# A dynamic-time-warping wave on VectorE: 55 of 70 side subtractions move to TensorE in the walk back, and the minimum goes ahead of the boundary shuffle

### What is the reference?

```python
def _align_one(small, large):                 # small: 1024 context rows, large: tokens of x
    D = _pairwise_euclidean(small, large)
    R = _dtw_cost(D)                          # r = d + min(up, left, diag)
    i_idx, j_idx, valid = _backtrack(R, T_small, T_large)   # argmin(diag, up, left), from the end
    contrib = small[i_idx] * valid[:, None]
    return zeros((T_large, d)).at[j_idx].add(contrib)

x = x + tanh(g_xattn[0]) * xattn0(ctx_1024, layernorm(x))   # vmap of _align_one
x = x + tanh(g_ffn[0]) * soft_moe(layernorm(x))             # dispatch, 512-wide MLP, combine
x = x + tanh(g_xattn[1]) * xattn1(layernorm(x), ctx_1024)
x = x + tanh(g_ffn[1]) * top2_moe(layernorm(x))             # 8 experts, hidden width 512
```

### What does the change do?

For steps 0 to 54 the side subtraction leaves the wave on VectorE. In the wave TensorE makes only the exit differences of these groups, which ScalarE stores; in a new loop behind the wave TensorE makes the side differences, then the tied exits and the weights, group by group from the latest down, while VectorE walks. Steps 55 to 69 keep the old way, the last of them with its exit test and its weights on VectorE. In each wave step the minimum comes first and the shuffle second, and the scan waits for both. Further: the squares of unit 6 are made by ScalarE, the last unit's transposes go to other banks and squares are summed earlier, the slot norms move from the walk's first step to its fifth and sixth, token transposes ahead of the experts move inside the first hidden product with one keep-warm group less, and the last expert's bias is added before the last but one expert's sum.

```diff
+    NORMS_AT = 4
+    GM = 11
+    S_MID = DG * GM
@@ scalar
+            def squares_side(h):
+                ...
+                a.activation(squares[0:N, SQ_SIDE % 2, h, :, :], ctx_v[0:N, 2 * q + h, TC * t:TC * t + TC, :],
+                             ACT.Square).then_inc(sq_side, 1)
...
+                    if m < GM:
+                        a.activation(exit_d[:, s0:s1, 1:R], spread(Z_BANKS[m % 2], s1 - s0), ACT.Copy).then_inc(exit_up, 1)
...
+            def late_side(k):
+                ...
+                a.activation(side_r[:, ring(s0):ring(s0) + DG, :], spread(A_BANKS[k % 2], DG), ACT.Sign,
+                             bias=tiny[:, 0:1]).then_inc(side_up, 1)
+            def late_exit(k):
+                ...
+                a.activation(up_r[:, ring(s0):ring(s0) + DG, :], spread(T_BANKS[k % 2], DG), ACT.Sign).then_inc(tied_up, 1)
+            def late_weights(k):
+                ...
+                a.activation(move_w[:, s0:s1, 1:R], spread(W_BANKS[k % 2], DG), ACT.Copy, bias=-EXIT).then_inc(weigh_up, 1)
@@ tensor
+            def late_sides(k):
+                ...
+                T.matmul(spread(A_BANKS[k % 2], DG), ident[:, :], cost[:, s0:s1, 1:R], start=True, stop=False)
+                T.matmul(spread(A_BANKS[k % 2], DG), neg_i[:, :], cost[:, s0:s1, 0:N],
+                         start=False, stop=True).then_inc(side_ps, 1)
+            def late_tied(k):      # two bf16 matmuls of 500 columns
+                ...
+            def late_weighed(k):   # three bf16 matmuls of 500 columns
+                ...
+            for k in range(GM + 2):
+                if k < GM:
+                    late_sides(k)
+                if 1 <= k <= GM:
+                    late_tied(k - 1)
+                if k >= 2:
+                    late_weighed(k - 2)
@@ vector, wave
-                v.stream_shuffle(cost[:, s + 1, 0:1], cost[:, s, N:R], from_above)
+                if s == STEPS - 1:
+                    side(s)
                 if s % DG == 0 and s >= 3 * DG:
                     dve.wait_ge(exit_ps, s // DG - 2)
                 v.tensor_tensor(least(s, s + 1)[:, 0, :], cost[:, s, 1:R], cost[:, s, 0:N], ALU.min).then_inc(wave_m, 1)
+                v.stream_shuffle(cost[:, s + 1, 0:1], cost[:, s, N:R], from_above).then_inc(edge_up, 1)
...
                 dve.wait_ge(wave_m, s + 1)
+                dve.wait_ge(edge_up, s + 1)
                 v.tensor_tensor_scan(cost[:, s + 1, 1:R], least(s, s + 1)[:, 0, :], cost[:, s + 1, 1:R],
                                      cost[:, s + 1, 0:1], ALU.min, ALU.add).then_inc(wave_r, 1)
-                ring_free(s)
-                side(s)
+                if S_MID <= s < STEPS - 1:
+                    side(s)
...
-                if u == UN:
-                    dve.wait_ge(prod_ps, UN)
+                if u == UN - 1:
                     wave_step(0)
...
+            v.tensor_tensor(last_gap, cost[:, STEPS, 0:N], least(STEPS - 1, STEPS)[:, 0, :], ALU.subtract).then_inc(last_z, 1)
+            dve.wait_ge(tie_up, 1)
+            dve.wait_ge(last_z, 1)
+            v.tensor_tensor(last_gap, last_gap, up_r[:, ring(STEPS - 1), :], ALU.is_lt).then_inc(last_z, 1)
@@ vector, experts
+                if e == E - 2:
+                    ...
+                    v.scalar_tensor_tensor(tokens(acc_t), wt_b[:, E - 1, :].rearrange("p (b s) -> p b s", b=B), b2_t[:, E - 1:E],
+                                           tokens(acc_t), ALU.mult, ALU.add).then_inc(acc_up, 1)
...
-            v.scalar_tensor_tensor(tokens(acc_t), wt_b[:, E - 1, :].rearrange("p (b s) -> p b s", b=B), b2_t[:, E - 1:E],
-                                   tokens(acc_t), ALU.mult, ALU.add).then_inc(acc_up, 1)
```

More of the change, by code:

```diff
@@ L67, in gated_stack @@
     EARLY_AT = 7
+    SQ_SIDE = 6
     assert DG * EARLY <= 2 * TC and DG <= TC
     ND = len(DSPANS)
-    SPANS = [(DG * n, DG * n + DG) for n in range(STEPS // DG - 1)] + [(STEPS - DG, STEPS - 2), (STEPS - 2, STEPS)]
+    SPANS = [(DG * n, DG * n + DG) for n in range(STEPS // DG - 1)] + [(STEPS - DG, STEPS - 1), (STEPS - 1, STEPS)]
     NSP = len(SPANS)
@@ L74, in gated_stack @@
     SLOTS_AT = 7
+    NORMS_AT = 4
+    GM = 11
+    S_MID = DG * GM
+    NWG = NSP - 1 - GM
     EXIT = 16384.0
     TIE = 2.0 ** -60
+    AWAY = -32768.0
     RING = 6
@@ L259, in gated_stack @@
         wave_r = sem("wave_r")
+        edge_up = sem("edge_up")
         gap_up = sem("gap_up")
@@ L263, in gated_stack @@
         exit_up = sem("exit_up")
+        side_ps = sem("side_ps")
+        side_up = sem("side_up")
+        tied_ps = sem("tied_ps")
+        tied_up = sem("tied_up")
         weigh_ps = sem("weigh_ps")
@@ L266, in gated_stack @@
         own_side = sem("own_side")
+        last_z = sem("last_z")
+        last_w = sem("last_w")
+        tie_up = sem("tie_up")
+        last_ps = sem("last_ps")
         scaled_i_up = sem("scaled_i_up")
@@ L367, in diagonal, with turn_bank @@
                            ap=[list(base.ap[0]), [LPB * STEPS, 2], [STEPS + 1, c1 - c0], [1, S]])
-        CT_BANKS, PROD_BANKS, TURN_BANKS = (0, 1, 2), (3, 4), (5, 6)
+        CT_BANKS, PROD_BANKS = (0, 1, 2), (3, 4)
+        def turn_bank(u, k):
+            return k if u == UN - 1 else 5 + k
         SMALL_ALL = 16 * 9
         CONSTS = 6
-        SIGN_LAG, EXIT_LAG, WEIGH_LAG = 3, 4, 5
+        SIGN_LAG, EXIT_LAG, WEIGH_LAG = 3, 4, 4
         Z_BANKS, W_BANKS = (3, 4), (6, 7)
+        LAST_BANK = Z_BANKS[(NSP - 1) % 2]
+        A_BANKS, T_BANKS = (1, 2), (4, 3)
         def hidden_bank(n):
@@ L421, in _ @@
             sp.dma_start(ew1_s, eW1.rearrange("e d f -> d e f")).then_inc(ew1_in, 16)
-            sp.wait_ge(gap_up, STEPS)
-            sp.wait_ge(exit_ps, NSP)
+            sp.wait_ge(gap_up, STEPS - S_MID)
+            sp.wait_ge(exit_ps, NSP - 1)
+            sp.wait_ge(side_ps, GM)
+            sp.wait_ge(last_z, 1)
             sp.dma_start(ew2_s, eW2.rearrange("e (q p) d -> p e q d", p=P)).then_inc(ew2_in, 16)
@@ L467, in _ @@
                    allow_small_or_imprecise_dtypes=True).then_inc(pads2, 1)
+            squared = 0
             for u in range(UN):
+                if u == SQ_SIDE:
+                    continue
                 t, q = unit(u)
@@ L473, in _ @@
                     pool.wait_ge(bb_up, TT)
-                if u >= 1:
-                    pool.wait_ge(sq_up, u)
+                if squared >= 1:
+                    pool.wait_ge(sq_up, squared)
                 if u >= 2:
@@ L553, in distances @@
                 a.activation(rows, rows, ACT.Sqrt).then_inc(dist_up, 1)
+            def squares_side(h):
+                t, q = unit(SQ_SIDE)
+                act.wait_ge(ctx_part[SQ_SIDE], 64)
+                act.wait_ge(aa_pool, SQ_SIDE - 1)
+                a.activation(squares[0:N, SQ_SIDE % 2, h, :, :], ctx_v[0:N, 2 * q + h, TC * t:TC * t + TC, :],
+                             ACT.Square).then_inc(sq_side, 1)
             for u in range(UN + 1):
@@ L563, in _ @@
                     rows_out(u - 1)
+                if u == SQ_SIDE:
+                    squares_side(0)
+                    squares_side(1)
                 if u == EARLY_AT + 2:
@@ L567, in _, with signed_at @@
                     distances(1, 7)
+            def signed_at(n):
+                m = n - SIGN_LAG
+                return (m,) if GM <= m < NSP - 2 else (m, m + 1) if m == NSP - 2 else ()
             for n in range(WEIGH_LAG + NSP):
@@ L571, in _ @@
                     distances(n, n % 3)
[L572 to L578, removed]
+                if 0 <= n - EXIT_LAG < NSP - 1:
                     m = n - EXIT_LAG
@@ L581, in _ @@
                     act.wait_ge(exit_ps, m + 1)
-                    a.activation(up_r[:, ring(s0):ring(s0) + s1 - s0, :], spread(Z_BANKS[m % 2], s1 - s0),
-                                 ACT.Sign).then_inc(exit_up, 1)
-                if 0 <= n - WEIGH_LAG < NSP:
+                    if m == 0:
+                        act.wait_ge(aa_pool, UN)
+                    if m < GM:
+                        a.activation(exit_d[:, s0:s1, 1:R], spread(Z_BANKS[m % 2], s1 - s0), ACT.Copy).then_inc(exit_up, 1)
+                    else:
+                        a.activation(up_r[:, ring(s0):ring(s0) + s1 - s0, :], spread(Z_BANKS[m % 2], s1 - s0),
+                                     ACT.Sign).then_inc(exit_up, 1)
+                if GM <= n - WEIGH_LAG < NSP - 1:
                     m = n - WEIGH_LAG
                     s0, s1 = SPANS[m]
-                    act.wait_ge(weigh_ps, m + 1)
-                    if m == 0:
-                        act.wait_ge(aa_pool, UN)
+                    act.wait_ge(weigh_ps, m - GM + 1)
                     a.activation(move_w[:, s0:s1, 1:R], spread(W_BANKS[m % 2], s1 - s0),
                                  ACT.Copy, bias=-EXIT).then_inc(weigh_up, 1)
+                for m in signed_at(n):
+                    s0, s1 = SPANS[m]
+                    act.wait_ge(gap_up, s1 - S_MID)
```

(132 more changed lines are left out.)

25 lines of the change are left out of this document (17 added, 8 removed).

### Where does the old version spend its time?

The page is one execution under the profiler, slowest core; times in us unless marked ns, Lnnn a source line. Parts: engine busy times, 40 slices in busy tenths (PEclk is TensorE's granted clock), DMA queues, the critical chain, the costliest instruction groups (busy, mean ns, idle before and its releaser), DMA issues.

```text
span 285.3 us, 4190 instructions
## 1 busy us (share of the span) xinstructions
PE 230.8 (81%) x1284; PEld 139.5 (49%) x1284; DVE 190.0 (67%) x923; ACT 145.8 (51%) x301; POOL 34.7 (12%) x35
## 2 busy tenths in 40 slices
PE   7899977988777579300059999999999899999995
PEld 7566645444342246200039984533444685555554
DVE  7599899999999978888887966931222815211124
ACT  6776857658656473000022847885556374444330
POOL 7699940000010000000000000000000000000000
PEclk9999999799999999855559999999999999999999
DMA  5999708000000017000000000000000000430001
GB/s 150 241 224 236 183 6 288 1 1 2 0 1 1 0 37 260 1 0 0 1 0 3 2 2 0 0 0 2 0 0 0 3 1 0 147 113 2 0 0 32
DMA packets 19204, 13.86 MB, mean 49 GB/s; under 512 B 1893, under 2 KB 17006, under 8 KB 19182
## 3 DMA queue, kind: packets, MB, share of 16 engines
q1 hardware_dynamic: 19182, 13.60, 17.4%
HBM read 13.35 MB, written 0.24 MB: 48 GB/s over the span
## 4 chain that ended last, share of the span: by engine, by line
PE 52%; DVE 38%; issue 4%; SPq 2%; DMA 2%; ACT 1%; DVEq 0%; ACTq 0%
DVE region_w L1249 10%; PE ps L1060 7%; PE ps L1070 7%; DVE xsq_s L1286 7%; PE ps L949 5%; PE ps L960 5%; DVE xsq_s L1278 5%; PE ps L880 4%; DVE xsq_s L1277 4%; PE ps L754 3%; DVE region_w L1241 3%; PE ps L740 3%; DVE region_x L1244 3%; PE ps L765 2%; DVE region_x L1233 2%
## 5 line engine op out<-in xcount | busy, mean ns | idle before, releaser
L706 ACT ACTIVATE region_x<-ps,b_t 128x448 f32<-128x448 f32 x32 | 19.8, 634 | 21.5 <-PE ps L1060 19.2
L479 POOL TENSOR_TENSOR region_x<-ctx_n 100x1280 f32<-100x1280 f32 x12 | 27.9, 2322 | 4.7 <-DVE bb_n L1189 3.3
L869 PE MATMUL ps<-keys_x,ones 128*100 128x344 f32 x4 | 2.6, 802 | 29.6 <-ACT keys_x L624 29.6
L673 ACT ACTIVATE region_x<-ps,d_inv 128x512 f32<-128x512 f32 x32 | 19.4, 688 | 13.3 <-PE ps L949 13.3
L1428 DVE SCALAR_TENSOR_TENSOR region_d<-ps,b_t,region_d 128x448 f32<-128x448 f32 x7 | 4.8, 684 | 28.0 <-PE ps L1070 27.9
L1249 DVE TENSOR_TENSOR_SCAN region_w<-region_x,region_w 128x100 f32<-128x100 f32 x50 | 21.3, 426 | 2.5
L1060 PE MATMUL ps<-xt_s,region_x 128*128 128x448 f32 x56 | 22.3, 541 | 0.0
L1286 DVE CUSTOM_DVE_ANT_0 xsq_s<-xsq_s,region_x 128x101 f32<-128x101 f32 x70 | 18.6, 265 | 5.6 <-ACT region_x L590 1.7
L1070 PE MATMUL ps<-region_x,region_w 128*128 128x448 f32 x56 | 22.2, 539 | 0.0
L577 ACT ACTIVATE region_x<-region_x,tiny 128x500 bf16<-128x500 bf16 (+2 forms) x15 | 10.2, 683 | 22.2 <-DVE region_x L1233 22.2
L1196 DVE TENSOR_REDUCE aa_n<-region_x 100x10 f32<-100x1280 f32 x12 | 17.8, 1485 | 5.0 <-POOL region_x L479 5.0
(11 more groups left out here) (206 smaller groups left out, 490.0 us busy)
## 6 DMA issues: line engine op xcount, KB each, us to landing
ctx_n<-in_ctx_dram SPq DMA_DIRECT2D x24, 240.0 KB
region_x<-in_L_ffn_W_dram SPq DMA_DIRECT2D x1, 2048.0 KB, 9.1
region_d<-wt_rows SPq DMA_DIRECT2D x8, 224.0 KB, 5.5
w_s<-in_L_ffn_w_dram SPq DMA_DIRECT2D x2, 256.0 KB, 4.5
ctx_n<-in_ctx_dram SPq DMA_DIRECT2D x24, 10.0 KB
se_n<-n_L_ffn_slot_embeds_dram SPq DMA_DIRECT2D x1, 256.0 KB, 4.6
x_s<-in_x_dram SPq DMA_DIRECT2D x2, 112.0 KB
out_dram<-x_s SPq DMA_DIRECT2D x4, 56.0 KB
```

The lines of the kernel that those rows point to most:

```text
L479: g.tensor_tensor(squares[0:N, u % 2, :, :, :], rows, rows, ALU.mult).then_inc(sq_up, 1)
L673: a.activation(h_s[:, n % NHR, :], bank(H_BANKS[n % 4]), ACT.Gelu, scale=d_inv[:, k, 2 * t + h:2 * t + h + 1]).then_inc(h_up, 1)
L706: a.activation(tokens(ht_s[:, e % 2, q, :]), bank(hidden_bank(n))[:, 0:B * S].rearrange("p (b s) -> p b s", b=B), ACT.Gelu, bias=b1_t[:, n ...
```

### How long did it take before?

| what | value |
|---|---|
| time, median of 3 runs | 287.62 us (287.6 to 288.45) |
| time of the profiled execution | 287.29 us, span 285.3 us |
| busy: PE, DVE, ACT, POOL | 230.8 us, 190.0 us, 145.8 us, 34.7 us |
| chain that ended last: PE, DVE | 52%, 38% of the span |
| its largest line | DVE scan L1249, 10% |
| DVE busy, 60 to 80 us and 80 to 100 us | 18.91 us and 18.84 us of 20 |
| granted TensorE clock, 100 to 120 us, 120 to 140 us | 0.98, 0.50 |
| L577, ACT sign of the side | x15, mean 683 ns |
| L822, PE matmul of the exits, 500 columns f32 (+2 forms) | x22, mean 625 ns |
| first step of the walk, idle before L1286 | 1.7 us, released by ACT L590 |

### What happened to the run time?

The edit cost 1.3% of the run time.

The changed kernel takes 291.86 us (median of 4 runs, 291.43 to 299.18) against 287.82 us for the kernel before (median of 4, 287.6 to 288.45). The ratio is 1.0131, 95% interval 1.0116 to 1.0146: it is slower by 1.3%, about 4 us. In some executions TensorE's granted clock is lower and the time several us longer, here 299.18 us; ratios and intervals leave these out, medians and highest times do not. The profiled execution spans 289.7 us, against 285.3 us.

What follows compares the result with a forecast made beforehand. The prediction took VectorE's serial step to bound the wave and the walk. It put the sum of its terms at 4.4 us less, giving 283.2 us, range 280.5 to 286.0.

Steps and rivals of the forecast that it cites:

- The wave step: Wave on VectorE: without the subtraction a step takes about 0.81 us; 0.03 us counted for each of 55 steps, 1.7 us.
- the second wait: Wave, ahead of the scan: reason to count 0.03 us saved a step instead of 0.04.
- the new loop of TensorE products: Behind the wave: about 2.5 us a group, should stay hidden as the walk consumes a group in 3.5 us.
- The front: Ahead of wave step 1: free banks for the last unit and earlier sums should take out 1.5 us.
- the idle ahead of the walk: Before the walk: the last step's weights on VectorE shorten 1.7 us of idle by about 0.5.
- the slot norms, moved to later steps: Start of the walk: the exposed slot norms give back 0.3 us.
- the last expert's bias addition: End of the kernel: the bias addition of 0.69 us leaves the chain.
- the reordered token transposes: Token transposes, reordered: they give about 0.3 us.
- The clock: TensorE in the walk: granted clock, 0.50 today, should stay high under the new loop's load.
- a starved walk: Walk: clock 0.50, a group takes 4.6 us, waits about 1.1 us for each of 11; about 291 us; slower chance 0.05.

### Why was the prediction wrong?

The forecast was 4.4 us less than the kernel before, and the time is 4.0 us more (291.86 against 287.82 us). The main cause is a second wait ahead of the scan in every step of the wave: it cost 4.1 us in the wave. Behind it come 3.0 us in which filler work on TensorE held up the last keys, and 1.5 us that the front was to give and did not.

**The wave step.** The prediction counted 0.03 us saved in each of 55 steps, 1.7 us in all. It took the scan to start 0.34 us after the minimum, and set 0.01 us aside for the second wait. The measured step without subtraction was 0.905 us, not 0.82, because the scan started 0.44 us after the minimum, and the wave from step 1 to step 69 grew from 59.27 to 62.47 us. Three runs divide this. With the shuffle put back ahead of the minimum and one wait the step was 0.82 us and the wave 57.55 us, 1.7 us shorter than before. That is the size forecast, but in the old order, so the agreement is luck. The new order with one wait made it 58.34 us (0.84 us a step), 0.8 us for the order. The second wait alone made it 62.47 us, 4.1 us more; dropping only that wait took the kernel from 291.86 to 287.25 us. So the step that failed is the price of a second wait: 0.01 us forecast, about 0.07 measured, and in the steps that kept their subtraction too (0.93 us against 0.86). Where the scan already had a wait for distances besides, in every fifth step, the further one cost 0.03 us. The gain of the new order itself was taken too large as well: the shuffle started 0.19 us after the minimum, not 0.16. In the kernel before, the steps that also waited for distances took 0.93 us against 0.86 for the others. That is this same 0.07 us, and it could have been read before.

**Why a second wait costs.** In the profile the extra wait is a row of VectorE's sequencer, mostly 21 ns long, 14 times before and 70 times after. It is the wait for the shuffle, the last thing to end ahead of the scan. With the row, the chain reads 0.03 us from the shuffle's end to the row, 0.02 us for the row and 0.04 us to the scan, 0.10 us with rounding. With one wait the scan started 0.04 us after the shuffle's end. Where the scan had a third wait, the row lasted 50 ns and the step 0.93 us instead of 0.905. The increments of the semaphores aren't what makes this difference, since they were the same with one wait and with two. The Trainium skill, page "VectorE: DVE Perf Modes", section "The DRAIN you can't avoid", says that in a chain of copies a semaphore after each operation costs nothing extra; no run here changes the increments alone. A second wait ahead of the minimum, for the exit products, cost nothing in the same kernel: its 21 ns passed while the scan was busy. So what costs is a row that stands behind the last thing waited for. Whether the scan would start sooner with its two waits written the other way round, so that the row holds the wait for the minimum, which ends first, was not run.

**TensorE's program behind the loop.** The prediction said that the new loop of TensorE products, which makes the weights group by group, would stay hidden behind the walk, and the walk indeed ran 48.3 us from first to last hit, as before, with no wait for weights. A group took TensorE 2.7 us there, against 2.3 to 2.5 forecast and 3.5 that the walk needs. What was left out, a term put at nothing, is what stands behind the loop in the same engine's program. The slots and the means moved from 106 to 116 us to 140 to 150 us, the early keys from 144 to 150.6 us, and the keep-warm products, filler that is to hold TensorE's clock up, from 148.4 to 153.8 us. They ended at 160.1 us, when the last keys had been ready since 156.9 us. That cost 3.0 us, the second cause; with 8 keep-warm products instead of 20 the kernel took 289.29 us, 2.6 us less. Part of the delay is the clock. After 2.6 us of idle TensorE was granted 0.50 from 154 to 156 us, and the 40 instructions of the filler took 6.25 us. At 1.00 it did 20 of them in 2 us (158 to 160 us), so 40 would have taken about 4 us, an estimate from these rows. With 8 products and one wait in the old order together the kernel took 284.04 us, 1.5% under the kernel before.

**The front.** The prediction took 1.5 us out of the front by freeing banks and summing squares earlier, since TensorE's last row in the chain ended 5 us before the first steps of the wave. Step 1 moved from 43.05 to 43.28 us instead. With the stores put back ahead of the sums TensorE was ready 0.9 us sooner and step 1 still scanned at 43.42 us. VectorE's own row of last sum, stores and first step fills that time: from the start of the last sum to the scan of step 1 it took 4.3 us before, 4.9 after, and 4.2 with the stores put back. So free banks for TensorE bought nothing there. GpSimd's last squares ended only 0.4 us sooner (38.35 us against 38.73), since of the 2.3 us that it no longer spent on unit 6 it lost 1.7 us in one wait for VectorE to free its buffer, and the stores left behind the last sum took more than that.

**Start of the walk and the slot norms.** With the last step's weights made on VectorE the idle ahead of the walk was to shrink by 0.5 us, and the slot norms, moved to later steps, were to give 0.3 us more. The idle before the walk's first hit fell by 0.5 us, from 2.8 to 2.3 us behind the last scan. The slot norms gave nothing back, and had nothing to give. In the kernel before they ended at 103.44 us, while the first hit waited for ScalarE's weights until 105.13 us, so they were not exposed; and the walk's length is unchanged.

**The end.** Forecast were 0.7 us for the last expert's bias addition, which leaves the end of the chain, and 0.3 us for the reordered token transposes. From the last expert product to the end the span took 7.7 us before and 7.0 us after. From the first to the second half of the first hidden product it took 2.5 us before and 2.2 us after. Both hold. Another 0.4 us of the 1.4 us that the span is shorter behind the keys' product lies elsewhere, and no run says where from.

**The clock.** The prediction said it would stay high under the loop's load. It was 0.50 from 120 to 140 us before, the lower of its two levels (1.2 GHz), and 1.00 after (2.4 GHz), so the way to a slower kernel that the prediction named, a starved walk, did not come. It came slower by another way.

**The sum.** The prediction's terms, 1.7, 1.5, 0.5, 0.3, 0.7 and 0.3 us, add up to 5.0 us, not to the 4.4 us that it took off 287.6 us; so the forecast by its own terms was 282.6 us. It also read 0.35 us for "now" against its 0.34 us from the minimum to the scan, but the 0.35 us run from the shuffle. Against 282.6 us the traces have 4.9 us more in the wave, 3.0 us at the last keys, 1.7 us in the front, 0.3 us for the slot norms and 0.4 us less at the end, which gives 292.1 us; 291.86 was measured.

### What carries over to other kernels?

In a serial loop of short steps on one engine count every wait ahead of every instruction: the first comes with the instruction, and a second one for what ends last cost 0.07 us here, twice what the operation taken out of the step saved. A second wait whose row passed while the engine was busy cost nothing. Look for a step of the kernel before that has the extra wait already, and read its price there. When work is put into an engine's idle time, follow that engine's program to the first thing someone waits for; filler such as keep-warm products, sized for the old schedule, becomes delay in the new one.

### What did the runs show of the hardware?

An operation of 0.24 us (the subtraction) gave back only 0.035 us of the step when it was taken out: it started 0.34 us after a scan of 0.43 us, and without it the minimum still started only 0.46 us after the scan. And what looks like the latency of the shuffle's result, 0.10 us from its end to the scan, was 0.035 us of it and about 0.07 us of a wait instruction, as the run with one wait showed.
